# Graph network with residual normalization: three of four row gathers of a group without a bounds check

**Trace summary.** The page is one execution under the profiler, slowest core; times in us unless marked ns, Lnnn a source line. Parts: engine busy times, 40 slices in busy tenths (PEclk is TensorE's granted clock), DMA queues, the critical chain, the costliest instruction groups (busy, mean ns, idle before and its releaser), DMA issues. The chain is left out here.

```text
span 584.9 us, 10576 instructions
## 1 busy us (share of the span) xinstructions
PE 435.0 (74%) x2990; PEld 404.8 (69%) x2990; DVE 358.9 (61%) x815; ACT 162.0 (28%) x426; POOL 432.3 (74%) x424
## 2 busy tenths in 40 slices
PE   5898786777766786886786678777677697677673
PEld 5887776676766785876675578767667586677572
DVE  3698566665665666657656656666566566665632
ACT  0334232332232232222223222233232323223220
POOL 6777777777777777777777777777777777777730
PEclk9999789978888978787888996888997978798865
DMA  7622222222222222222222222222222222222210
GB/s 233 154 71 62 64 69 63 68 63 62 68 62 61 68 63 68 66 59 72 59 63 70 60 60 71 63 68 63 63 68 63 63 68 63 62 67 64 60 31 10
DMA packets 33128, 40.24 MB, mean 69 GB/s; under 512 B 15881, under 2 KB 22618, under 8 KB 33114
## 3 DMA queue, kind: packets, MB, share of 16 engines
q0 software_dynamic: 13312, 27.29, 19.5%
q1 hardware_dynamic: 15680, 10.46, 6.0%
q10 hardware_dynamic: 4122, 2.31, 1.4%
HBM read 36.77 MB, written 3.25 MB: 68 GB/s over the span
## 5 line engine op out<-in xcount | busy, mean ns | idle before, releaser
L268 POOL DMA_INDIRECT xg<-table_src,idx x400 | 414.9, 1037 | 121.9 <-issue 121.6
L400 PE MATMUL ps_m<-oh,h_sb 128*128 128x96 f32 x832 | 130.7, 307 | 130.0 <-DVE acc L727 129.5
L400 PEld LDWEIGHTS ps_m<-oh,h_sb 128*128 128x128 f32 x832 | 115.3, 215 | 149.3 <-issue 103.9
L712 DVE TENSOR_TENSOR h_pre<-ps_h,xg 128x512 f32<-128x512 f32 x100 | 69.1, 691 | 176.4 <-DMA xg<-table_src,idx 173.3
L388 PE MATMUL ps_h<-rhs,lhs 128*128 128x128 f32 x832 | 139.2, 319 | 1.5 <-ACT xgt L551 1.1
L388 PEld LDWEIGHTS ps_h<-rhs,lhs 128*128 128x128 f32 x832 | 126.3, 231 | 2.6 <-issue 1.7
L545 ACT ACTIVATE lhs<-ps_t 96x512 f32<-96x512 f32 x104 | 61.4, 590 | 219.9 <-PE ps_t L364 219.8
L697 DVE TENSOR_REDUCE ohsum<-oh 128x96 f32<-128x384 f32 x104 | 85.5, 822 | 3.6
L715 DVE SCALAR_TENSOR_TENSOR h_sb<-h_pre 128x512 f32<-128x512 f32 x104 | 71.9, 692 | 5.5
L364 PE MATMUL ps_t<-ident,oh 128*96 128x128 f32 x416 | 72.7, 305 | 0.0
L692 DVE TENSOR_TENSOR oh<-iota_f,rel 128x384 f32<-128x384 f32 x104 | 57.1, 549 | 0.0
(11 more groups left out here) (102 smaller groups left out, 336.6 us busy)
## 6 DMA issues: line engine op xcount, KB each, us to landing
lhs<-in_eT SPq DMA_DIRECT2D x52, 128.0 KB, 2.8
xg<-table_src,idx POOLq DMA_INDIRECT x400
table_src<-tab SPq DMA_DIRECT2D x6, 256.0 KB
out_rows<-y_sb ACTq DMA_DIRECT2D x25, 60.0 KB
xt_sb<-in_xT SPq DMA_DIRECT2D x2, 512.0 KB, 8.1
idx<-in_srcT SPq DMA_DIRECT2D x52, 4.0 KB
xt_sb<-in_xT SPq DMA_DIRECT2D x1, 525.5 KB, 5.1
w_sb<-in_weights ACTq DMA_DIRECT2D x1, 448.0 KB, 7.2
```

Source lines behind the costliest of these rows:

```text
L268: pool.indirect_dma_start(out=xg[:, g, j * P:(j + 1) * P], out_offset=None, in_=table[:, :], in_offset=bass.IndirectOffsetOnAxis(ap=idx[:, ...
L400: mm = pe.matmul(ps_m[:, 0:WIN], h_sb[:, g % 2, j * P:(j + 1) * P], oh[:, g, j, :], start=(j == 0), stop=(j == TILES - 1))
L712: dve.tensor_tensor(h_pre[:, :], ps_h[:, g % 2, :], xg[:, g, :], ALU.add).then_inc(pre_added, 1)
```

**Old kernel.**

| | before |
|---|---|
| median of 3 runs | 586.51 us |
| profiled execution, span | 584.9 us |
| GpSimd busy | 432.3 us, 74% |
| TensorE matmuls busy | 435.0 us, 74% |
| TensorE weight loads busy | 404.8 us, 69% |
| VectorE busy | 358.9 us, 61% |
| ScalarE busy | 162.0 us, 28% |
| software DMA queue | 13,312 packets, 27.29 MB, 19.5% of 16 engines |

**Reference program.**

```python
e_in = e_feat @ We + be + (node_feat[src] @ Ws + bs) + (node_feat[dst] @ Wd + bd)
e_emb = leaky_relu(e_in @ T1 + tb1, 0.2) @ T2 + tb2
message = segment_sum(e_emb, dst, num_segments=n)
h = node_feat @ Wpd + bpd + (message @ Wpe + bpe)
h = leaky_relu(h) @ P1 + pb1
h = leaky_relu(h) @ P2 + pb2
out = leaky_relu(h) @ P3 + pb3
x = layernorm(x + out)
```

**Change tried.** The first gather of each group keeps its bounds check against a register that holds the last row's number. The other three are given none. The register is still written once for each group, and the gathers read the same indices and write the same tiles.

```diff
@@ -268,7 +268,7 @@
                     pool.indirect_dma_start(
                         out=xg[:, g, j * P:(j + 1) * P], out_offset=None, in_=table[:, :],
                         in_offset=bass.IndirectOffsetOnAxis(ap=idx[:, g // 2, col:col + 1], axis=0),
-                        bounds_check=bound, oob_is_err=True).then_inc(gathered[g], 16)
+                        bounds_check=bound if j == 0 else None, oob_is_err=True).then_inc(gathered[g], 16)
```

**Forecast.** The prediction took GpSimd to bound the kernel from the first table gather to the last. Dropping the check from 300 gathers at 0.035 us each saves 10.5 us: 586.5 - 10.5 = 576 us, range 552 to 589 us.

**After the run.** The edit saved 2.8% of the run time.

| | before | after |
|---|---|---|
| median | 586.44 us (4 runs) | 570.02 us (4 runs, 565.76 to 571.31) |
| after : before | | 0.9718, 95% interval 0.9677 to 0.9759 |
| profiled execution, span | 584.9 us | 568.9 us |
| GpSimd busy | 432.3 us | 415.4 us |
| TensorE matmuls busy | 435.0 us | 423.0 us |

The kernel became 16.4 us faster. The page of the kernel after shows the groups that answer to the earlier trace rows: calls, then busy time and mean ns of one, then the idle time just ahead of them.

The account below looks back on a forecast made before the run.

Parts of the forecast that it names:

- GpSimd bounds the kernel: 400 table gathers, 25.1 to 560.6 us: GpSimd sets the pace throughout, gathers and gaps together 536.8 us.
- Each ns of a gather moves the end: Table gathers: time leaving a gather or its gap moves the end equally; some 24 us behind the last gather stay.
- The check is about 4% of a gather, 0.035 us, and 300 of them bring 10.5 us: 300 of 400 table gathers: losing the check saves 0.03 to 0.04 us each, 300 x 0.035 = 10.5 us.
- The 1.01 us are 7.9 ns for each index: One gather's 1.01 us on GpSimd: 7.9 ns per index for reading, address, descriptors and check.
- The check is hidden in the address loop, time unchanged: Gathers on GpSimd: check fused into the address loop costs nothing, time stays 586.5 us; within 0.3%: chance 0.27.
- An unbounded gather gets register instructions, slower: Gaps before 300 gathers: register instructions add 0.04 us each, giving 598.5 us; slower by over 0.3%: chance 0.13.
- The gathers of step 0 add nothing, the table's stores hold them: Step 0: its twelve changed gathers add nothing sure, as the table's stores must finish before the table is gathered.

**Why the prediction was right, and which term was too small.**

**Main cause.** The gathers on GpSimd form one unbroken chain from the start of the table's use almost to the end, and the bounds check was a real part of each. Unchecked, the shortest gather took 940 instead of 1006 ns. The 400 table gathers lost 16.5 us of busy time, with the same gaps of 121.9 us between them, and the kernel went from 586.4 to 570.0 us, 16.4 us. The forecast was 576 us, from 552 to 589 us.

**"GpSimd bounds the kernel": right.** It was read from the gaps, since all but two gathers were preceded by the same 0.30 us that the profile puts down to nothing but issue. The buffers bear it out: the addition that frees a group's buffer ended 14.0 us (median, at least 6.7 us) before the first gather into it from step 2 on. Two additions to the changed kernel confirm it: a memset in VectorE's wait, 17.2 us in all, left the time at 569.2 us, and one on GpSimd for each of 96 groups moved the last gather by 11.2 us and the time by 10.9 us, to 580.9 us. Busy shares would not have told this: TensorE and GpSimd both stood at 74%.

**"Each ns of a gather moves the end": right.** The last gather started 16.7 us earlier and the span ended 16.0 us earlier. What follows the start of the last gather remained about 24 us (24.3 before, 25.0 after).

**"The check is about 4% of a gather, 0.035 us, and 300 of them bring 10.5 us": the step that was off in size.** No row had priced it, so that the guess came within a factor of two was in part luck, and the range down to 552 us had room for a check of 115 ns. The change took 66 ns, 6.5%, from the shortest gather, nearly twice the estimate. The sum with measured terms: 300 x 66 ns = 19.8 us, less 100 x 15 ns = 1.5 us because the checked gather among unchecked ones takes 1021 instead of 1006 ns at its shortest, leaves 18.3 us. Measured were 16.5 us. The rest was lost in gathers that are lengthened beyond the shortest of their kind: over the 400 this came to 12.6 us before and 14.3 us after, above all in the third of a group, whose mean fell by 46 ns only. The error had two halves that partly cancel: too small a check, and no allowance for what would be given back.

**What the check consists of.** The estimate took it for a comparison of 128 indices alone. With the check kept on all four gathers and only the error on a bad index given up, the shortest gather took 992 instead of 1006 ns and the kernel 579.4 us; so the error accounts for 14 ns. With gathers of 128 and 64 rows in one kernel, checked and unchecked ones differed by 82 and by 63 ns. That speaks against a cost for each index alone, under which the difference would have halved; how the check's time divides is not shown, since gathers of 128 rows moved by 15 to 21 ns with their neighbours. The page "DMA: Bandwidth & Descriptors" of the Trainium skill, section "SWDGE vs HWDGE vs iDMA", says that a program on GpSimd computes these descriptors. The trace agrees that the time of a gather is GpSimd's own and changes with an option that moves no bytes (27.29 MB in both).

**"The 1.01 us are 7.9 ns for each index": wrong as a picture of the gather.** With 64 rows instead of 128 an unchecked gather took 903 instead of 945 ns, 0.7 ns for each row left out. Most of the time does not depend on the number of indices between these sizes.

**"The check is hidden in the address loop, time unchanged": wrong,** by the 940 against 1006 ns.

**"An unbounded gather gets register instructions, slower": wrong.** The gaps before the table gathers summed to 121.9 us in both kernels.

**"The gathers of step 0 add nothing, the table's stores hold them": wrong in reason, and right in size by luck.** The first table gather started at 24.9 instead of 25.1 us, 0.31 us after the gather ahead of it and released by no wait. Twelve shorter gathers should have brought 0.8 us there. The very first gather started 0.16 us later and took 1.53 instead of 1.16 us, which ate most of it. In the kernel with memsets on GpSimd, which begin after step 1, the first gather took 1.17 us, and the first table gather started at 24.3 us, the whole 0.8 us earlier.

**What stays open.** Why a checked gather among unchecked ones is 15 ns longer and an unchecked one among checked ones 21 ns longer than its like (961 against 940 ns) was not isolated. What lengthens gathers beyond their shortest was tested by no run, but the traces point at VectorE. In the kernel after, 94 of the 400 table gathers took over 20 ns more than the shortest of their place; 91 of these overlapped its compare of edge positions (`oh<-iota_f,rel`) or the layer norm's statistics (BATCH_NORM and RECIPROCAL), though 60 others that did were not lengthened. Of the 71 gathers that no VectorE instruction overlapped, none was lengthened by more than 7 ns. A kernel with all four gathers unchecked was not run.

**What to carry to other kernels.**

Where one engine issues work in an unbroken chain, price the options of its instructions: 66 ns of each of 300 gathers were worth 2.8% of the kernel, though nothing moved less data. Find the bound by the releasers of the gaps, not by busy shares. With one gather of four unchecked the kernel took 578.45 us and with three 570.02 us, and in both traces the gathers that lost the check are the ones that became shorter. The gain comes from each single gather, though not in exact proportion, and the price is that a bad index in those is no longer caught.

**What the runs showed of the hardware that was not expected.**

A gather of 64 rows isn't much cheaper for GpSimd than one of 128: unchecked 903 against 945 ns, checked 966 against 1027 ns at the shortest. A memset of 128x128 put behind a gather widened the gap by only 0.08 us for its 0.22 us, since it ran mostly in the 0.30 us gap between two gathers; the gap that remained after it was 0.17 us. With it the 400 table gathers took 4.1 us more, so that the 96 memsets cost the chain 11.2 us, 0.12 us each.
